# Own slots for the first images and the second pair, and unread products in the ramp of a slot-scheduled ViT block

## What was changed

The general shifts of the ramp are replaced by tables: images 0 to 3 and pair 1 (and two steps of pair 2) get their own slots. Image 0 makes its values in slot 3 instead of 7; image 1 keeps its load and statistics and has its transposition and projections two slots later; images 2 and 3 have theirs one slot or a few later. Pair 1's later dot products, gates and first merges move two to four slots back, with its last merges and its store where they were. The second group of weights (w1) moves from slots 1 to 6 to slots 31 to 35, with the waits this asks for. In SyncE's program `get` now comes before `put` in a slot. In twenty slots TensorE makes products of 128 x 128 by 128 x 256 fp16 into the bank of the transposes that nobody reads, 140 in all (12, 8, 12, 12 and sixteen times 6).

```diff
@@ -48,27 +48,37 @@
            get_q=5, get_k=6, v=7, v_out=8, sa=10, top=18, mt=20, row=20, sb=23, pv=25, tb=26, half0=29, half1=33, res=34,
            ln2_stats=36, ln2_rstd=37, ln2_norm=39, tr2=40, n2_out=41, up0=43, up1=44, up2=45, up3=46, relu0=44, relu1=45,
            relu2=46, relu3=47, down=48, mlp=49, out_add=50, store=51)
-FRONT = ("load_h", "ln1_stats", "ln1_rstd", "ln1_norm", "tr1", "n1_out", "qt", "q_out", "kt", "k_out", "put_q", "put_k",
-         "get_q", "get_k", "v", "v_out")
-FRONT_SHIFT = {1: -6, 3: -4}
+
+LAST = IMAGES - 1
+OWN = {0: dict(v=3, v_out=4, get_q=4, get_k=5),
+       1: dict(load_h=-5, ln1_stats=-3, ln1_rstd=-2, ln1_norm=0, tr1=3, n1_out=4, qt=5, q_out=6, kt=6, k_out=7, put_q=6, put_k=7,
+               get_q=7, get_k=8, v=7, v_out=8),
+       2: dict(load_h=9, ln1_stats=13, ln1_rstd=14, ln1_norm=15, tr1=16, n1_out=17, qt=18, q_out=19, kt=19, k_out=20, put_q=20,
+               put_k=21, get_q=22, get_k=23, v=24, v_out=25),
+       3: dict(load_h=13, ln1_stats=15, ln1_rstd=16, ln1_norm=18, tr1=20, n1_out=21, qt=22, q_out=23, kt=23, k_out=24, put_q=24,
+               put_k=25, get_q=26, get_k=27, v=28, v_out=29)}
 
 TOFF = dict(x_load=-45, wave_cols=-40, wave_rows=-39, wave_2=-38, wave_3=-36, dot0=-28, dot1=-26, dot2=-25, dots_2=-22,
             dots_3=-20, sums=-18, logits=-18, expo=-17, gates=-16, scale_deep=-15, scale_1_0=-14, scale_1_1=-13,
             scale_1_2=-12, merge_3=-14, merge_2=-13, merge_lo=-12, merge_hi=-11, merge_even=-10, merge_odd=-10, h_store=-9)
-DOT_SHIFT = {1: 3}
-
-LAST = IMAGES - 1
-TAIL = {LAST - 1: dict(ln2_stats=147, ln2_rstd=148, ln2_norm=149, tr2=151, n2_out=152, up0=153, up1=154, up2=155, up3=156,
+
+PAIR_OWN = {1: dict(dot0=-9, dot1=-5, dot2=-4, dots_2=0, dots_3=1, sums=2, logits=2, expo=3, gates=3, scale_deep=3, scale_1_0=4,
+                    scale_1_1=4, scale_1_2=4, merge_3=4, merge_2=5, merge_lo=5, merge_hi=6, merge_even=6, merge_odd=6, h_store=7),
+            2: dict(wave_2=-1, wave_3=1)}
+
+OWN.update({LAST - 1: dict(ln2_stats=147, ln2_rstd=148, ln2_norm=149, tr2=151, n2_out=152, up0=153, up1=154, up2=155, up3=156,
                        relu0=154, relu1=155, relu2=156, relu3=157, down=158, mlp=159, out_add=160, store=161),
         LAST: dict(res=153, ln2_stats=154, ln2_rstd=154, ln2_norm=155, tr2=157, n2_out=158, up0=159, up1=160, up2=161, up3=162,
-                   relu0=160, relu1=161, relu2=162, relu3=163, down=163, mlp=164, store=165)}
+                   relu0=160, relu1=161, relu2=162, relu3=163, down=163, mlp=164, store=165)})
 FIRST_SLOT = min(TOFF.values())
-LAST_SLOT = max(TAIL[LAST].values())
+LAST_SLOT = max(OWN[LAST].values())
 
 W_GROUPS = (dict(max=-20, sum=-17, scale=-10, split=-9, matrices=(0, 3)),
-            dict(max=1, sum=3, scale=3, split=6, matrices=(3, 4)))
+            dict(max=31, sum=34, scale=34, split=35, matrices=(3, 4)))
 W2_SLOT = 8
-FLOOR_SLOT = 5
+FLOOR_SLOT = -8
+
+IDLE_PRODUCTS = {-2: 12, 0: 8, 8: 12, 9: 12, **{slot: 6 for slot in range(10, 26)}}
 CONST_SLOT = -11
 EARLY_SPLITS, EARLY_MERGES, EARLY_GATES = 1, 1, 1
 
@@ -89,9 +99,7 @@
 
 
 def slot_of(name, i):
-    if name in TAIL.get(i, ()):
-        return TAIL[i][name]
-    return 8 * i + OFF[name] + (FRONT_SHIFT.get(i, 0) if name in FRONT else 0)
+    return OWN.get(i, {}).get(name, 8 * i + OFF[name])
 
 
 def image_at(slot, name):
@@ -109,11 +117,16 @@
     return (i, g) if not rest and 0 <= i < IMAGES else None
 
 
+def pair_slot(name, k):
+    return PAIR_OWN.get(k, {}).get(name, TOFF[name] + 16 * k)
+
+
 def pair_at(slot, name):
-    for k in range(PAIRS):
-        if slot == TOFF[name] + 16 * k + (DOT_SHIFT.get(k, 0) if name in ("dot0", "dot1", "dot2") else 0):
-            return k
-    return None
+    return next((k for k in range(PAIRS) if pair_slot(name, k) == slot), None)
+
+
+def sums_before(slot):
+    return sum(pair_slot("sums", k) < slot for k in range(PAIRS))
 
 
 def issued(slot, name, per=1):
@@ -450,6 +463,14 @@
                                              merged[at:at + 32, :, :]).then_inc(h_stored, 16)
 
                     for t, name in enumerate("qk"):
+                        if (i := image_at(slot, f"get_{name}")) is not None:
+                            sp.wait_ge(put_done[t][i % 2], 48 * (i // 2 + 1))
+                            if i >= STACK_BUFS:
+                                sp.wait_ge(S["sb_done"], DUOS * (i - STACK_BUFS + 1))
+                            src = qk_dram[t, i % STACK_BUFS].rearrange("g r j t -> (g r) j t")
+                            sp.dma_start(stack[t][:, i % STACK_BUFS], src).then_inc(got[t][i % 2], 16)
+
+                    for t, name in enumerate("qk"):
                         if (i := image_at(slot, f"put_{name}")) is not None:
                             if i >= STACK_BUFS:
                                 sp.wait_ge(got[t][i % 2], 16 * ((i - STACK_BUFS) // 2 + 1))
@@ -462,14 +483,6 @@
                                         dst = qk_dram[t, i % STACK_BUFS, :, block_ * HD:(block_ + 1) * HD]
                                         sp.dma_start(dst.rearrange("g d j t -> (d j) g t"),
                                                      parts[t][:, part]).then_inc(put_done[t][i % 2], 16)
-
-                    for t, name in enumerate("qk"):
-                        if (i := image_at(slot, f"get_{name}")) is not None:
-                            sp.wait_ge(put_done[t][i % 2], 48 * (i // 2 + 1))
-                            if i >= STACK_BUFS:
-                                sp.wait_ge(S["sb_done"], DUOS * (i - STACK_BUFS + 1))
-                            src = qk_dram[t, i % STACK_BUFS].rearrange("g r j t -> (g r) j t")
-                            sp.dma_start(stack[t][:, i % STACK_BUFS], src).then_inc(got[t][i % 2], 16)
 
                     if (i := image_at(slot, "load_h")) is not None:
                         sp.wait_ge(h_stored, 64 * (i // 2 + 1))
@@ -1016,8 +1029,10 @@
                             pe.wait_ge(S["heads_t_ready"], quarters)
                         if (n := issued(slot, "mt")):
                             pe.wait_ge(S["row_ready"], n)
-                        if (n := sum(TOFF["sums"] + 16 * k < slot for k in range(PAIRS))):
+                        if (n := sums_before(slot)):
                             pe.wait_ge(S["logits_in"], n)
+                        if slot > W_GROUPS[1]["sum"]:
+                            pe.wait_ge(S["w_scale_in"], 2)
                         attend(i, g)
                     if (turn := quarter_at(slot, "tb")) is not None:
                         i, g = turn
@@ -1039,7 +1054,7 @@
                             pe.wait_ge(const_in, 32)
                         if k == 1:
                             pe.wait_ge(S["w_ready"], 1)
-                        if k == 2:
+                        if slot > W_GROUPS[1]["sum"]:
                             pe.wait_ge(S["w_scale_in"], 2)
                         if quarters:
                             pe.wait_ge(S["heads_t_ready"], quarters)
@@ -1052,8 +1067,12 @@
                             pe.wait_ge(S["w_abs_in"], n + 1)
                             if n == 1:
                                 pe.wait_ge(S["w_ready"], 1)
-                            if (m := sum(TOFF["sums"] + 16 * k < slot for k in range(PAIRS))):
+                            if (m := sums_before(slot)):
                                 pe.wait_ge(S["logits_in"], m)
+                            if (m := issued(slot, "mt")):
+                                pe.wait_ge(S["row_ready"], m)
+                            if quarters:
+                                pe.wait_ge(S["heads_t_ready"], quarters)
                             mm(w_sum_ps, ones[:], w_abs[:], start=True, stop=True).then_inc(S["w_sum_done"], 1)
                         if slot == group["split"]:
                             pe.wait_ge(S["w_scale_in"], n + 1)
@@ -1127,6 +1146,13 @@
                                                lambda part, k: n2t[:, part, k, :])
                             last.then_inc(S["up_done"], 1)
 
+                    if slot in IDLE_PRODUCTS:
+                        if slot == min(IDLE_PRODUCTS):
+                            pe.wait_ge(S["w_ready"], 1)
+                            pe.wait_ge(S["stats1"], 1)
+                        for _ in range(IDLE_PRODUCTS[slot]):
+                            mm(ps_t[:, 0:E], wqkv_16[:, 0, 0, 0, 0:P], wqkv_16[:, 0, 0, 0, :], start=True, stop=True)
+
                 run_slots(body)
```

## The computation

```python
for _ in range(3):
    cur, h, v, d = _dwt2(cur)
aw = sigmoid(cur.reshape(B, -1) @ Wa + ba); rec = cur * aw
for (h, v, d), (Wd, bd) in zip(reversed(details), det_params):
    w = softmax(flat @ Wd + bd)
    rec = _idwt2(rec, h * w[:, 0], v * w[:, 1], d * w[:, 2])
h = rec
h = h + attention(layernorm(h))            # q, k, v projections, masked softmax over 3 chunks
h = h + ffn(layernorm(h))                  # relu(x w1 + b1), fp8 rounding, times w2 + b2
```

## Baseline

| | |
|---|---|
| median of 3 runs | 468.3 us (466.37 to 469.63) |
| profiled execution | 469.37 us, span 467.6 us |
| TensorE (PE) busy | 382.1 us (82%) |
| VectorE (DVE) busy | 315.1 us (67%) |
| ScalarE (ACT) busy | 292.4 us (63%) |
| GpSimd (POOL) busy | 241.1 us (52%) |
| mean granted TensorE clock | 0.942 |

### One profiled run, no edit

How to read it: one execution, slowest core, us unless ns; L and a number is a source line. 1 busy time by engine, 2 the same in 40 slices (tenths; PEclk the granted TensorE clock), 3 DMA queues, 4 the chain that set the end, 5 groups by cost and what they waited for, 6 DMA issues and landing times.

```text
span 467.6 us, 11300 instructions
## 1 busy us (share of the span) xinstructions
PE 382.1 (82%) x4021; PEld 254.7 (54%) x4021; DVE 315.1 (67%) x750; ACT 292.4 (63%) x580; POOL 241.1 (52%) x502
## 2 busy tenths in 40 slices
PE   0002845786878999999999999999999998988966
PEld 0001522343445676666667676767676665655654
DVE  6897386577767868886997798676767655542131
ACT  1012340434676688778968795888677775878743
POOL 9877486565369528954895483265403112131130
PEclk9999995578697999999999999999999999999999
DMA  8650374157034235452645244525344251000001
GB/s 329 234 156 24 111 208 132 39 173 218 25 116 135 88 119 158 115 167 89 190 113 170 59 126 126 149 58 170 108 121 114 74 147 44 14 25 0 24 25 48
DMA packets 52155, 53.08 MB, mean 114 GB/s; under 512 B 4465, under 2 KB 46065, under 8 KB 51825
## 3 DMA queue, kind: packets, MB, share of 16 engines
q1 hardware_dynamic: 52098, 52.34, 36.7%
HBM read 31.20 MB, written 22.17 MB: 114 GB/s over the span
## 4 chain that ended last, share of the span: by engine, by line
PE 55%; issue 19%; DVE 13%; POOL 4%; DVEq 3%; DMA 2%; ACT 2%; SPq 1%; POOLq 1%; ACTq 0%
PE ps_g L956 26%; PE ps_h L982 7%; PE ps_a L965 5%; PE ps_g L1115 4%; PE ps_t L990 3%; PE ps_b L973 3%; PE ps_g L953 3%; PE ps_g L1077 3%; DVE tops L824 3%; DVE dot_junk L884 2%; POOL rstd L553 1%; POOL w_sb L586 1%; DMA h<-h_dram 1%; DVE stats L871 1%; DVE dot_junk L893 1%
## 5 line engine op out<-in xcount | busy, mean ns | idle before, releaser
L824 DVE TENSOR_REDUCE tops<-ps_a 128x4 f32<-128x768 f32 x128 | 122.2, 955 | 55.6 <-PE ps_a L965 53.1
L647 ACT ACTIVATE probs<-ps_b,exp_scale 128x768 f32<-128x768 f32 x128 | 115.0, 898 | 14.2 <-PE ps_b L973 14.2
L956 PE MATMUL ps_g<-wqkv_sb,w 128*128 128x256 f16 x768 | 95.1, 275 | 1.8 <-DVE wqkv_sb L811 1.8
L956 PEld LDWEIGHTS ps_g<-wqkv_sb,w 128*128 128x128 f16 x768 | 71.9, 99 | 20.7 <-issue 10.8
L636 ACT ACTIVATE wqkv_sb<-ps_g,small_sb,w_scales 128x256 fp8e4<-128x256 f32 x128 | 64.8, 557 | 27.5 <-PE ps_g L956 26.7
L581 POOL TENSOR_TENSOR w_raw<-w_raw,h 128x512 f32<-128x512 f32 x16 | 20.3, 1268 | 106.3 <-DVE w_raw L859 105.8
L956 PE MATMUL ps_g<-n1t,wqkv 128*128 128x256 f16 x384 | 61.9, 305 | 0.0
L965 PE MATMUL ps_a<-stack_k,stack_q 52*128 52x192 f16 x512 | 46.7, 264 | 17.3 <-DVE tops L824 16.7
L982 PE MATMUL ps_h<-probs,vals 128*32 128x192 f32 x1024 | 57.4, 344 | 0.4 <-ACT probs L647 0.4
L973 PE MATMUL ps_b<-stack_q,stack_k 53*128 53x192 f16 x512 | 44.2, 251 | 1.6 <-ACT probs L647 1.6
L956 PEld LDWEIGHTS ps_g<-n1t,wqkv 128*128 128x128 f16 x384 | 35.7, 107 | 15.4 <-issue 3.8
(11 more groups left out here) (151 smaller groups left out, 624.8 us busy)
## 6 DMA issues: line engine op xcount, KB each, us to landing
stack_q<-qk_dram SPq DMA_DIRECT2D x16, 512.0 KB, 3.8
stack_k<-qk_dram SPq DMA_DIRECT2D x16, 512.0 KB, 4.8
qk_dram<-parts_q SPq DMA_DIRECT2D x48, 128.0 KB, 1.9
qk_dram<-parts_k SPq DMA_DIRECT2D x48, 128.0 KB, 1.9
xb<-x SPq DMA_DIRECT2D x8, 512.0 KB, 3.8
h_dram<-merged SPq DMA_DIRECT2D x32, 128.0 KB, 2.6
h<-h_dram SPq DMA_DIRECT2D x32, 128.0 KB, 3.6
out<-w_sb SPq DMA_DIRECT2D x16, 128.0 KB, 1.9
```

The lines of the kernel that those rows point to most:

```text
L647: nc.scalar.activation(probs[:, j % 4], ps_b[:, :, 0:2 * SPAN], ACT.Exp, scale=exp_scale[:, 0:1]).then_inc(S["exp_done"], 1)
L824: V.tensor_reduce(tops[:, i % 2, j::DUOS], ps_a[:, :, 0:2 * SPAN].rearrange("p g (b t) -> p g b t", b=2), AX_X, ALU.max).then_inc(S["max_d ...
L956: last = mm(dst, weights(a, k), tokens(b, k), start=(bias is None and n == 0 and k == 0), stop=(n == len(HI_LO) - 1 and k == 1))
```

## Forecast, written ahead of the run

TensorE was taken to set the pace from 168 us on, so the gain had to come from reaching that state earlier. 468.3 - 7 - 3 - 1 + 2.5 was given as about 459.5 us; predicted 459 us, range 450 to 467.

## On the chip

New time over old: 1.0086, so slower.

The changed kernel takes 471.19 us (median of 20 runs, 467.4 to 473.79), the kernel before 467.69 us, also of 20 and timed beside it. The ratio is 1.0086, 95% interval 1.0065 to 1.0107: slower by 0.9%, about 4 us. The forecast was 459 us with a range of 450 to 467.

The account below looks back on a forecast made before the run.

Parts of the forecast that it names:

- The split of w1 leaves the chain, 3.25 us, and values of image 0 are made ahead of it: 3 us gained.: Ramp, VectorE: w1's split, 3.25 us on the chain at 64.56 us, moves to slot 35, image 0's values ahead; 3 us gained.
- 2 us at most: Ramp: spreading image 1's h and the second pair's later dots frees the maxima, limited by image 2's h load (4.38 us).
- Where the split lands, TensorE may once wait for it: 1 us.: Slot 35, VectorE busy 19.68 of 24 us, TensorE all 24: products may once wait for the split; 1 us lost.
- The higher clock is worth 7 us.: Ramp, 72 to 144 us: TensorE's 26.5 us at about 0.58 clock become about 15.5; 7 of those 11 us counted.
- The charge for the unread products, 1.5 us: Sixteen slots, six unread products each: 0.76 us a slot, 12 us in all, mostly while TensorE would wait; 1.5 us charged.
- the slower kernel of 476 us: Ramp clock stays at half, sixteen slots take 1.39 us more each, late split stalls steady part; slower by over 1%: 0.11.

## Review

### Why the prediction was wrong

**The direction was wrong. The main cause is the move of the second weight group (w1) to slots 31 to 35; a second one, nearly as large, is that one put to DRAM moved by a slot in SyncE's program.** The changed kernel took 471.19 us where 459 us was forecast, 0.86% above the kernel before (1.0065 to 1.0107). With the group back in slots 1 to 6 and all the rest of the change kept, the kernel took 467.03 us, a ratio of 1.0008 (0.9978 to 1.0038): the slowdown is gone. With the late group alone put into the kernel before, it took 474.85 us, a ratio of 1.0185 (1.0132 to 1.0237).

**"The split of w1 leaves the chain, 3.25 us, and values of image 0 are made ahead of it: 3 us gained."** This step failed. The split of w1 was on the chain that ended last, but close behind it stood another path: the load of image 2's h, which hangs on the second pair's merges and store. With the late group alone in the kernel before, the first maxima came 4.4 us earlier, but that store only 1.4 us, so VectorE waited 3.8 us for h and the first row of maxima (sent out once image 0's are complete) came 0.4 us earlier. In the changed kernel VectorE waited 5.39 us there, and the chain that ended last ran through the second pair's merges, SyncE and this load. The prediction named the load, but only as the limit of one term ("2 us at most", 1 us in its sum); it limited all terms of the ramp's first half. The row it read for it, 4.38 us at 110.64 us, is also not image 2's: before the change image 2's h was loaded from 70.80 us and its statistics came at 76.50 us without a wait; the row at 110.64 us follows the third pair's store of 103.47 us.

**"Where the split lands, TensorE may once wait for it: 1 us."** This term was mis-sized. Slot 35 was at 131 to 136 us, not in the steady part from 168 us on that the charge was read from. There VectorE was the engine waited for: TensorE waited 5.00 us for the maxima behind the split, against 1.34 us at the same place before, 3.7 us more, and a lead of 4.1 us in front of this gap was 0.4 us behind it. Nor is the split the whole group: its maximum, 2.28 us on VectorE, had run at 45.93 us before the change, out of the chain, and in slot 31 its end stood on it (119.95 us, 2.19 us). The charge left out the maximum and ScalarE's half of the split (2.01 us) altogether. And the granted clock of TensorE, which stood idle there, was lower: 0.62 from 132 to 144 us, against 0.83 before the change and 0.73 with the group back in its old slots.

**"The higher clock is worth 7 us."** That the clock would rise was right: it went up from 0.64 to 0.87 between 84 and 96 us and from 0.60 to 0.95 between 120 and 132 us, six projections took 0.76 us at 90 us where they had taken 1.40 us, and without the unread products the clock between 84 and 96 us was 0.61. The Trainium skill, TensorE: Matmul & The Clock Gate, Part 1, "What's actually happening", says that activity releases the throttle. The traces agree, by the 0.61 without the products and the 0.87 with them. But the worth of it was wrong. The 7 us took TensorE's time in the ramp for the path, while after the change the path from 62 to 79 us went through merges, store and load: the second pair's store began at 65.74 us with and without the change. Without the products the kernel took 471.8 us, a ratio of 1.0109 (1.0069 to 1.0150), which cannot be told from the changed kernel's 1.0086 (1.0065 to 1.0107). So what the products give by the clock, less what they cost, is about 1 us and not clear of noise; even from end to end of the two intervals it is 4 us. What it would be with the two losses undone was not run.

**The charge for the unread products, 1.5 us, and the slower kernel of 476 us.** A cost of the products was not seen: taking them out made nothing faster. (The charge was worked out from 96 products, six in each of sixteen slots; the change has 140. And the sum as written, 468.3 - 7 - 3 - 1 + 2.5, is 459.8 us and not 459.5.) The 476 us were priced by a clock that stays at half and a late split that stalls the steady part; of these only a stall by the late split came, and it came in the ramp.

**What the prediction put at nothing: SyncE's order.** The put of image 1's k to DRAM went from slot 6 to slot 7, behind SyncE's wait for the second pair's merges. The next get waits for that put, and the load of image 2's h stands behind the get: 74.28 us instead of 70.80 us. With that put moved back one slot alone, the changed kernel took 467.35 us (ratio 1.0022, 0.9992 to 1.0051); with it and the early weight group together 465.06 us (ratio 0.9951, 0.9921 to 0.9982). So the rest of the change, with these two parts undone, is a gain of 0.5%, 2 us of the forecast 9. Of the two costs the weights are the larger by the ratios (0.78% against 0.64%), but these lie within each other's noise; that each is real is shown by the kernel with both undone, which is faster than each kernel with one undone (0.9951 against 1.0008 and 1.0022). Which part of the rest gives the gain (the own slots, the order of get and put, or the products) was not taken apart.

**What stays open.** In its trace the changed kernel with the earlier put alone gains 1.4 us at the first row and nothing at 137 us, where the late split takes it back, yet the median is 0.6% better than the changed kernel's; one execution doesn't show why. The profiled execution of the changed kernel lost 2.8 us to a clock of 0.55 to 0.60 near its end. With sixteen more unread products in the tail, whose profiled execution held 1.00 there, the ratio stayed at 1.0092 (1.0058 to 1.0126), and the changed kernel's executions with a low and with a high mean clock have the same median (471.2 and 471.1 us), so this is a property of single executions and not the cause of the 0.9%. Why moving the weights costs 1.85% in the kernel before and 0.8% in the changed one is shown only in part: in the kernel before with the late group, which has no unread products, six projections at 129 us and again at 130.5 us took 1.40 us each time, where the changed kernel took 0.76 and 0.78 us.

### What to carry to other kernels

Before work is moved off the critical chain, look for what ends just behind it on another path: here a load from DRAM, due behind another pair's merges and store, stood close behind the freed 3.25 us, so the removal was worth 0.4 us at the next milestone, while the new place cost TensorE 3.7 us of waiting. Price the new place by the stretch in which the slot really runs and by all steps of the moved group, the maximum and the other engine's half too. In a program of slots, look at every in-order queue, the DMA issuer's as well: one put moved by one slot across a wait delayed the get behind it by 4.6 us (73.90 us, not 69.32 us) and the load behind that by 3.5 us (74.28 us, not 70.80 us). And a profiled execution is one execution: the same ramp gave a last row of maxima at 417.3 us in one and at 415.3 us in another.

### What the runs showed of the hardware

The same instruction took different times in different surroundings: the split of w1 on VectorE (128 x 2048, f32 to f16) took 3.25 us at 64.6 us before the change, 2.80 us at 60.9 us with the earlier put and the early group, 2.40 us at 59.95 us with the early group alone, and 2.35 us at 133 us in the changed kernel. The cause was not tested. That GpSimd is busy doesn't explain it alone: while the split ran it was busy 3.00 of 3.24 us in the first, 2.66 of 2.80 us in the second, all 2.40 us in the third and 0.85 of 2.30 us in the last. The DMA share in the same stretches was 0.93, 0.35, 0.18 and 0.01, in the order of the times. GpSimd's own work was longer beside the split too: in the third case its merge of 128 x 256 took 2.77 us, in the changed kernel, without the split there, 0.72 us.

The granted clock can fall in one execution's tail and hold in another's: 0.55 at 452 us in the changed kernel, 1.00 there in the one profiled execution before the change and in that with sixteen products more. The same sixteen fp8 products then take 2.91 us against 1.76 us.
